# A selective state-space scan whose input term is formed on TensorE instead of VectorE

## What was changed

TensorE forms the finished term B x delta x in PSUM. The limbs of B and of delta x (nine products of three limbs each, for two pairs: 18 rows) are laid out in `um`, and a slot has 16 matmuls of 18 rows x 64 columns of weights (B) against 128 columns (delta x), in four row groups. VectorE no longer multiplies by B. The state is laid out anew, so that a half slot is four stretches of 256 columns, of which GpSimd decays 192 and VectorE 64. The products of A and delta take 128 rows (72 of them hold limbs, the others zeros) in place of 32. The limbs go through DRAM (`ud`, `ub`) and from there into `row` and `um`. The loops hold six periods instead of three; the storing of y is one group of five DMAs a chunk, and a copy of y (`yq`) falls away.

```diff
-C_STEP, Z_STEP, YQ_STEP, TR_STEP = 0, 2, 19, 23
+DV = 1
+
+C_STEP, Z_STEP, TR_STEP = 0, 2, 23
 CZ_STEP, ZA_STEP, ZL_STEP, P0_STEP, P1_STEP = 1, 3, 4, 8, 12
 DX_STEPS = (0, 2, 4, 7, 9, 11, 14, 16, 18, 21)
-Y_STEPS = (1, 3, 6, 8, 12, 14, 17, 19)
-EV_STEPS = (5, 10, 16, 21)
+Y_STEPS = (1, 3, 6, 8, 13, 15, 17, 20)
+EV_STEPS = (5, 10, 16, 22)
...
-        hb = [sb(f"h{k}", [128, T, PAIRS, HALF]) for k in range(3)]
-
-        row = [sb(f"row{k}", [128, 16, 2, COLS], BF16) for k in range(3)]
-        al = sb("al", [128, 3, 16, 128], BF16)
-        cz = [sb(f"cz{k}", [128, PAIRS // 2, 2, 48]) for k in range(3)]
+
+        hb = [sb(f"h{k}", [128, 4, T, 8, HALF]) for k in range(3)]
+
+        row = [sb(f"row{k}", [128, 16, COLS], BF16) for k in range(2)]
+        al = sb("al", [128, HALF, 128], BF16)
+
+        um = [sb(f"um{k}", [128, 3, HALF, T * 8], BF16) for k in range(2)]
+        cz = [sb(f"cz{k}", [128, PAIRS // 2, 4, 16]) for k in range(2)]
...
+        psX = ps("psX", [128, 2, 2, 512])
...
+        ub = nc.dram_tensor("ub", [2, 6, 2, 2, 128, T * 8], BF16, kind="Internal").ap()
+        ud = nc.dram_tensor("ud", [2, 3, 128, COLS], BF16, kind="Internal").ap()
+        alz = nc.dram_tensor("alz", [3, 128 * HALF * 128], BF16, kind="Internal").ap()
...
-            def rows_out(c, c0):
-
-                k = c0 % 3
-
+                at_c = snap(sp, c - FIRST[l])
+                if l == 1:
+                    there = snap(sp, c - (FIRST[1] - 1))
+                    sp.wait_ge(S["s_xin"], there)
+                else:
+                    there = snap(sp, c * 2 - (FIRST[2] - 1) * 2)
+                    sp.wait_ge(S["s_xq"], there)
+                src = xin[c0 % 3] if l == 1 else xq
+                sp.dma_start(x_dram[l][bass.ds(at_c, 1), :, :].rearrange("c p n -> (c p) n"), src[:]).then_inc(S["s_x1s"], 16)
+
+            def limbs_out(c, c0):
+
+                k, there = c0 % 2, snap(sp, c * 32 + 32)
                 sp.wait_ge(S["s_p2"], c + 1)
-                for r in LIMB9:
-                    if r % 3 == 0:
-                        sp.dma_start(row[k][r:128:16, :, :, :], d3[:, r // 3, :]).then_inc(s_row[k], 16)
-                    else:
-                        sp.dma_start(row[k][r:128:16, :, 0, :], d3[:, r // 3, zone]).then_inc(s_row[k], 16)
-
-            def store_y(c, c0, half, l):
-
-                at_t, there = [snap(sp, (c - FIRST[l]) * T + t) for t in range(T)], snap(sp, c * YG + (2 * half + 2))
+                for a in range(2):
+                    sp.dma_start(ud[k, :, :, 80 * a:80 * a + 80].rearrange("j n x -> n j x"), d3[:, a, 0, :, :]).then_inc(S["s_ud"], 16)
+                for a in range(2):
+                    sp.dma_start(ub[k, :, :, a].rearrange("q x n g -> n (q x) g"), d3[:, a, 1:3, :, :].rearrange("p q l (x g) -> p (q l x) g", x=2)).then_inc(S["s_us"], 16)
+                sp.wait_ge(S["s_ud"], there)
+                for j in range(3):
+                    src = ud[k, j].rearrange("(g e) x -> g (e x)", e=16).unsqueeze(0).broadcast_to([3, 8, 16 * COLS])
+                    sp.dma_start(row[k][24 * j:24 * j + 24, :, :], src).then_inc(s_row[k], 16)
+
+            def limbs_in(c, c0):
+
+                k, there, free = c0 % 2, snap(sp, c * 32 + 32), snap(sp, c * SLOTS - SLOTS)
+                sp.wait_ge(S["s_us"], there)
+                wait(sp, S["s_dxb"], free, (c0 - 1) * SLOTS)
+                for x in range(2):
+                    for r in LIMB9:
+                        j, i = r // 3, r % 3
+                        sp.dma_start(um[k][9 * x + r:128:32, x:3:2 - x, :, :],
+                                     ub[k, j:4 + i:3 + i - j, x].rearrange("q a (b n) g -> (a b) q (n g)", b=2)).then_inc(s_um[k], 16)
...
+                if ls[2] is not None:
+                    limbs_in(p + 1, p0 + 1)
                 if l is not None and l > 0:
                     store_x(c, c0, l)
                 if l is not None:
-                    rows_out(c, c0)
-                if ls[0] is not None:
-                    store_y(p - 1, p0 - 1, 0, ls[0])
+                    limbs_out(c, c0)
...
-                    t, es = s // 2, slice(32 * (s % 2), 32 * (s % 2) + 32)
-                    now = hb[k][:, t, :, es]
+                    t, es = s // 2, slice(256 * (s % 2), 256 * (s % 2) + 256 - HALF * DV)
+                    now = columns(hb[k])[:, :, t, es]
                     if t == 0:
-                        before = hb[(k + 2) % 3][:, T - 1, :, es]
+                        before = columns(hb[(k + 2) % 3])[:, :, T - 1, es]
                     else:
-                        before = hb[k][:, t - 1, :, es]
+                        before = columns(hb[k])[:, :, t - 1, es]
...
+            def decay(p, p0, k, s):
+                t, es = s // 2, slice(256 * (s % 2) + 256 - HALF * DV, 256 * (s % 2) + 256)
+                now = columns(hb[k])[:, :, t, es]
+                before = columns(hb[(k + 2) % 3])[:, :, T - 1, es] if t == 0 else columns(hb[k])[:, :, t - 1, es]
+                if s == 0:
+                    dve.wait_ge(S["s_exp"], p * STEPS + STEPS)
+                if t == 0 and p0 in FIRST:
+                    nc.vector.memset(now, 0.0).then_inc(S["s_v"], 1)
+                else:
+                    wait(dve, S["s_h"], p * SLOTS + (s - 1), p0 * SLOTS + s - 1)
+                    nc.vector.tensor_tensor(now, now, before, ALU.mult).then_inc(S["s_v"], 1)
...
+                if ls[1] is not None and DV:
+                    decay(p, p0, k, 0)
+                    decay(p, p0, k, 1)
                 for s in range(SLOTS):
-                    t, es = s // 2, slice(32 * (s % 2), 32 * (s % 2) + 32)
+                    t, es = s // 2, slice(256 * (s % 2), 256 * (s % 2) + 256)
                     if ls[1] is not None:
                         n = p * SLOTS + (s + 1)
 
+                        now = columns(hb[k])[:, :, t, es]
                         dve.wait_ge(S["s_dxb"], n)
-                        if s == 0:
-                            dve.wait_ge(S["s_bt"], p + 1)
-                        b_t = bt[k][:, t * PAIRS:(t + 1) * PAIRS].unsqueeze(1).broadcast_to([128, 32, PAIRS])
-                        nc.vector.tensor_tensor(psX[:, s % 2], psX[:, s % 2], b_t, ALU.mult).then_inc(S["s_m"], 1)
-
-                        now = hb[k][:, t, :, es]
-                        dve.wait_ge(S["s_m"], n)
+                        if DV:
+                            dve.wait_ge(S["s_v"], n)
                         dve.wait_ge(S["s_u"], n)
-                        nc.vector.tensor_tensor(now, now, psX[:, s % 2].rearrange("p e n -> p n e"), ALU.add).then_inc(S["s_h"], 1)
+                        nc.vector.tensor_tensor(now, now, psX[:, s % 2].rearrange("p a (x c) -> p (a x) c", x=2), ALU.add).then_inc(S["s_h"], 1)
+                        if s + 2 < SLOTS and DV:
+                            decay(p, p0, k, s + 2)
...
-            def dx_broadcast(c, c0, k, s):
-                t = s // 2
+            pe.wait_ge(S["s_w1"], 2)
+
+            def products(c, c0, s):
+
+                k, t, hf = c0 % 2, s // 2, s % 2
+                if s == 0:
+                    pe.wait_ge(s_um[k], halves(c, c0) * PRODUCTS)
                 wait(pe, S["s_h"], c * SLOTS + (s - 1), c0 * SLOTS + s - 1)
-                for v in (0, 1):
-                    q = 2 * (s % 2) + v
-                    r = slice(32 * q, 32 * q + 32)
-                    last = nc.tensor.matmul(psX[:, s % 2, 16 * v:16 * v + 16, :], sel[r, :], row[k][r, :, 1, t * PAIRS:(t + 1) * PAIRS],
-                                            start=True, stop=True)
+                for j in range(4):
+                    g = t * 8 + hf * 4 + j
+                    for r in range(4):
+                        a, b, rows = r // 2, r % 2, slice(32 * r, 32 * r + 18)
+                        out = psX[64 * b:64 * b + 64, hf, a, :].rearrange("p (x f) -> p x f", x=2)[:, :, HALF * j:HALF * j + HALF]
+                        last = nc.tensor.matmul(out, um[k][rows, 2, :, g], um[k][rows, 0:2, :, g], start=True, stop=True)
                 last.then_inc(S["s_dxb"], 1)
...
-            def delta_broadcast(c, c0, k, i, l):
-                q, j, ne = GROUPS[i]
+            def delta_broadcast(c, c0, i, l):
+                (q, j, ne), k = GROUPS[i], c0 % 2
                 if i == 0:
-                    pe.wait_ge(s_row[k], thirds(c, c0) * ROWS)
+                    pe.wait_ge(s_row[k], halves(c, c0) * ROWS)
                     if c0 in FIRST:
-                        pe.wait_ge(S["s_al"], 18 * 16 * (3 if l else 1))
+                        pe.wait_ge(S["s_al"], 16 * (l + 1))
                 if c0 > 0 or i >= 2:
                     pe.wait_ge(S["s_exp"], c * STEPS + (i - 1))
-                r = slice(32 * q, 32 * q + 32)
                 for v in range(ne):
-                    last = nc.tensor.matmul(psD[i % 2][:, v * COLS:(v + 1) * COLS], al[r, l, j + v, :], row[k][r, j + v, 0, :], start=True, stop=True)
```

(127 more changed lines are left out.)

118 lines of the change are left out of this document (61 added, 57 removed).

## What the kernel has to compute

```python
A = -jnp.exp(A_log)                                    # [64 channels e, 64 states n]
dbc = jnp.einsum('ble,ce->blc', x, W_dbc)
delta, Bm, Cm = jnp.split(dbc, [DT_RANK, DT_RANK + N_STATE], axis=-1)
delta = jax.nn.softplus(jnp.einsum('blr,er->ble', delta, W_dt) + b_dt)
dA = jnp.exp(delta[..., None] * A)
dBx = (delta * x)[..., None] * Bm[:, :, None, :]
# h[t] = h[t-1] * dA[t] + dBx[t]
y = jnp.einsum('blen,bln->ble', hs, Cm) + Dp * x
```

## The kernel as it stood

| | |
|---|---|
| median time, three runs | 8155.22 us |
| profiled execution | 8153.25 us, span 8151.5 us |
| TensorE (PE) busy | 7012.8 us, 86%, 43998 matmuls |
| VectorE (DVE) busy | 7214.7 us, 89% |
| ScalarE (ACT) busy | 4746.2 us, 58% |
| GpSimd (POOL) busy | 6165.6 us, 76% |
| granted TensorE clock, 40 slices | 9555555555555555555555555555555555565569 |
| DMA | 579385 packets, 221.95 MB, of them 361722 under 512 B |

### Its profile

The page is one execution under the profiler, slowest core; times in us unless marked ns, Lnnn a source line. Parts: engine busy times, 40 slices in busy tenths (PEclk is TensorE's granted clock), DMA queues, the critical chain, the costliest instruction groups (busy, mean ns, idle before and its releaser), DMA issues. The chain is left out here.

```text
span 8151.5 us, 154645 instructions
## 1 busy us (share of the span) xinstructions
PE 7012.8 (86%) x43998; PEld 2910.6 (36%) x43998; DVE 7214.7 (89%) x8001; ACT 4746.2 (58%) x10919; POOL 6165.6 (76%) x2676
## 2 busy tenths in 40 slices
PE   6888888888888888888888888888888888859979
PEld 2333333333333333333333333333333333236645
DVE  6999999999999999999999999999999999843358
ACT  5666666666666666666666666666666666523322
POOL 6888888888888888888888888888888888800000
PEclk9555555555555555555555555555555555565569
DMA  1011010010110101101111111111111111120000
GB/s 28 24 25 25 23 25 25 24 25 23 26 25 23 25 24 25 25 23 26 29 38 36 36 36 36 37 37 38 36 37 37 36 37 36 26 35 0 0 2 14
DMA packets 579385, 221.95 MB, mean 27 GB/s; under 512 B 361722, under 2 KB 579037, under 8 KB 579294
## 3 DMA queue, kind: packets, MB, share of 16 engines
q1 hardware_dynamic: 579294, 220.82, 10.9%
HBM read 56.87 MB, written 33.95 MB: 11 GB/s over the span
## 5 line engine op out<-in xcount | busy, mean ns | idle before, releaser
L266 POOL TENSOR_TENSOR h<-h 128x1024 f32<-128x1024 f32 x2624 | 6104.9, 2345 | 935.5 <-DVE h L303 791.1
L405 ACT ACTIVATE h<-psD 128x480 f32<-128x480 f32 (+1 forms) x6312 | 3526.0, 589 | 2182.2 <-PE psD L485 2160.7
L303 DVE TENSOR_TENSOR h<-h,psX 128x1024 f32<-128x1024 f32 x2630 | 3210.3, 1221 | 298.8 <-POOL h L266 211.1
L485 PE MATMUL psD<-row,al 32*128 32x160 bf16 x16832 | 2837.2, 317 | 466.3 <-ACT h L405 435.9
L298 DVE TENSOR_TENSOR psX<-psX,bt 128x1024 f32<-128x1024 f32 x2630 | 3221.0, 1225 | 13.1 <-issue 8.9
L497 PE MATMUL psC<-h,cz 128*32 128x320 f32 x16832 | 2628.4, 717 | 5.4 <-DVE h L303 3.0
L485 PEld LDWEIGHTS psD<-row,al 32*128 32x128 bf16 x16832 | 1386.0, 116 | 2050.5 <-ACT h L405 1683.7
L428 PE MATMUL psX<-row,sel 32*128 32x512 bf16 x5260 | 1530.4, 578 | 364.5 <-DVE h L303 330.8
L428 PEld LDWEIGHTS psX<-row,sel 32*128 32x128 bf16 x5260 | 268.5, 98 | 1901.9 <-DVE h L303 1147.5
L497 PEld LDWEIGHTS psC<-h,cz 128*32 128x32 f32 x16832 | 414.9, 137 | 514.3 <-issue 360.8
L702 POOL TENSOR_TENSOR hT<-hx,hT 128x352 f32 (+1 forms) x17 | 15.7, 925 | 668.6 <-ACT hx L921 668.6
(11 more groups left out here) (123 smaller groups left out, 3849.8 us busy)
## 6 DMA issues: line engine op xcount, KB each, us to landing
row<-d SPq DMA_DIRECT2D x789, 80.0 KB
row<-d SPq DMA_DIRECT2D x1578, 40.0 KB
y<-ysb SPq DMA_DIRECT2D x2630, 8.0 KB, 1.7
yld<-y SPq DMA_DIRECT2D x112, 160.0 KB, 2.4
xin<-xT_in SPq DMA_DIRECT2D x150, 80.0 KB, 1.8
xprev<-xT_in SPq DMA_DIRECT2D x75, 160.0 KB, 2.5
x<-xin SPq DMA_DIRECT2D x113, 80.0 KB, 2.2
xprev<-x SPq DMA_DIRECT2D x37, 160.0 KB, 2.5
```

Of the source, the lines that this page charges most:

```text
L266: nc.gpsimd.tensor_tensor(now, now, before, ALU.mult).then_inc(S["s_u"], 1)
L303: nc.vector.tensor_tensor(now, now, psX[:, s % 2].rearrange("p e n -> p n e"), ALU.add).then_inc(S["s_h"], 1)
L405: nc.scalar.activation(hb[ke][:, :, :, e0:e0 + ne].rearrange("p t n e -> p (t n) e"), psD[i % 2][:, 0:ne * COLS].rearrange("p (e c) -> p c ...
L485: last = nc.tensor.matmul(psD[i % 2][:, v * COLS:(v + 1) * COLS], al[r, l, j + v, :], row[k][r, j + v, 0, :], start=True, stop=True)
```

## On the chip

Slower: a run takes 31.8% more time than it did.

The changed kernel takes 10746.51 us (four runs, 10737.62 to 10752.51) against 8156.16 us before, measured together: a ratio of 1.3176, 95% interval 1.3153 to 1.3199. It is about a third slower, and outside the forecast range of 6150 to 7900 us.

The account below looks back on a forecast made before the run. VectorE bound the old chunk at about 27 us; with the clock risen, four evenly loaded engines would take about 21.5 us. 263 chunks give 5650 us, plus about 1050 unchanged: about 6700 us, range 6150 to 7900.

Parts of the forecast that it names:

- Step one: Product block on TensorE: 16 small matmuls with 16 weight loads, estimated 0.6 to 0.9 us per slot if four row groups overlap.
- Step two: TensorE's clock, mean 0.55 before: expected to rise for much of the time, putting TensorE below the other engines.
- Step three: TensorE's total: 25 to 28 us a chunk at the slow clock, 31 us with products over 1.3 us per slot.
- The strongest way to the other side: TensorE: clock stays low, small matmuls nearly one after another, over 1.3 us per slot; 31 us a chunk, 9200 us; slower 0.12.
- Step four: State-space part: four evenly loaded engines with handshakes take about 21.5 us a chunk, 263 chunks giving 5650 us.
- the two trips and their small pieces: Limbs through DRAM in 80-byte and 160-byte pieces, deltas perhaps late: 1 us a chunk, in the range's upper part.
- Their decays: GpSimd's decay falls from 2345 to 1760 ns; VectorE gains ten decays of 256 elements a chunk, 430 ns each.

## Looking back

### Why the prediction was wrong

The forecast was 6700 us; the kernel took 10746.5. It put VectorE, GpSimd and ScalarE at 17 to 18.5 us a chunk, and TensorE at 25 to 28 at the low clock and below the others at a higher one. TensorE was busy 33.6 us a chunk, mostly at the low clock.

**The main cause.** A product matmul streams 128 columns of `um` that lie 80 bytes apart. Streamed like that, a block of 512 columns per row group takes 1.31 us, whether it is 16 matmuls or four; with as many columns read one behind the other (other elements of the same tile) it takes 0.64 us at the low clock and 0.41 at the full one. With only this operand read contiguously the changed kernel went from 10746.5 to 8545.3 us; with the weights contiguous too, to 8493.0 us. So about 2250 of the 2590 us that the change lost hang on how the operands of these matmuls are read, 2201 of them on the streamed one. TensorE was busy 94% of the first layer, so its time is the kernel's.

**How a slower block becomes 2250 us.** There are two parts, read from the groups' busy time per chunk with strided and with contiguous operands. The products themselves fell from 13.1 to 4.4 us. The other matmuls, unchanged in number and shape, fell too: the outputs from 9.9 to 6.7 us and A times delta from 11.1 to 8.3 us, as the granted clock rose from 0.54 to 0.83. TensorE's busy time fell from 33.6 to 18.7 us a chunk, and the chunk from 35.8 to 27.8, the rest being a new wait.

**Step one, the size of the product block.** The forecast put it at 0.6 to 0.9 us, an estimate whose nearest row was the pair of old copies (578 ns each, side by side). It was 1.31 us. The old copies read their columns in stretches of 32 elements one behind the other; here every column is 40 elements from the next. The Trainium skill, "SBUF — State Buffer", section "Door 1: The DMA port swizzle", says that accesses to SBUF run at full rate when consecutive ones fall into the same 16-byte line, at least two to a line, and pay for each crossing to a new line; it puts the reach that costs nothing at 8 elements for bf16. The runs here agree in direction: every element of the 80-byte steps is in another line, and the block took 1.31 us against 0.64 at the low clock. Steps in between weren't tried.

**Step two, the clock.** The forecast expected the clock to rise for much of the time, because A times delta now fills 128 rows and because the old kernel's last slices, whole-array matmuls, had been granted 0.9. The second ground was misread: only the very last slice was at 0.9, the four before it at 0.5 to 0.6. The first was right as far as it goes: in the kernel before, this edit alone took the mean clock from 0.55 to 0.73. In the changed kernel the clock stayed at 0.54, although TensorE was busy 94% of the time and those matmuls had their 128 rows. Exchanging the strided reads for contiguous ones raised it to 0.83. So the busier kernel had the lower clock, and a busy share alone didn't tell here what clock would be granted. That the slow streaming between the dense blocks held the clock down is shown by the exchange; how it does so isn't. The strided block itself gained nothing from the full clock. The changed kernel's timeline (start us, us) has the same block twice, once ahead of six psD matmuls at the full clock (0.59 us) and once ahead of six at the low one (0.98 us). The last two lines are windows over the two blocks, with the granted clock third from the end:

```profile
2014.11 1.31 PE L500 MATMUL psX<-um 18*64 18x128 bf16 x16
2015.36 0.59 PE L554 MATMUL psD<-row,al 128*128 128x160 bf16 x6
...
2021.05 1.31 PE L500 MATMUL psX<-um 18*64 18x128 bf16 x16
2022.30 0.98 PE L554 MATMUL psD<-row,al 128*128 128x160 bf16 x6
...
2014.00:2015.00 1.00, 1.00 (x20) 0.72 (x16) 0.87 (x3) 0.46 (x2) 1.00 (x2) 1.00 0.22 67
...
2021.00:2022.00 1.00, 1.00 (x20) 0.73 (x16) 0.39 (x1) 0.31 (x1) 1.00 (x1) 0.50 0.26 56
```

It is 1.31 us both times.

**Step three, the sum for the rest of TensorE.** The strongest way to the other side was called: a clock that stays low and over 1.3 us a slot. It named 31 us of TensorE a chunk and 9200 us. The clock and the 1.3 us came true, but TensorE was busy 33.6 us and the chunk took 35.8. Its mechanism, small matmuls and weight loads nearly one after another, was not it either: four wide matmuls in place of 16 gave 10735.3 us, no change. So the 1.3 us was met by luck.

What was left out is in the other groups. 31 us less ten blocks of 1.3 leaves 18 us for the outputs, A times delta and the small matmuls. Their groups measured 9.9 + 11.1 + 2.3 = 23.3 us; counted once where records overlap at their ends, TensorE was busy 21.7 us a chunk with them. They had not grown: in the kernel before, it was busy 21.8 us a chunk with the same groups (2445.9 us in 112.1 chunks) and 23.1 with the copies of delta x as well. The copies' records come to 5.8 us a chunk, but only 1.3 of them ran beside nothing, and 18 us is about what is left when all 5.8 are taken off. The rest lay beside A times delta, as the timeline of the kernel before shows:

```profile
2001.10 0.61 PE L428 MATMUL psX<-row,sel 32*128 32x512 bf16 x2
2001.11 1.00 PE L485 MATMUL psD<-row,al 32*128 32x160 bf16 x6
```

So taking the copies away freed little, and the products, which ran after and before the others and not beside them, came on top nearly whole: 11.8 of their 13.1 us.

**Step four, four evenly loaded engines at 21.5 us a chunk.** No run came near. With the strided reads gone, a chunk of the first layer took 27.8 us, and TensorE waited 6.0 us of them for delta's limbs from DRAM (652 us in 109 times), where the forecast had allowed 1 us. Issuing those three DMAs a period earlier did not help the whole (8676.4 us: 26.6 us a chunk in the first layer, but 31.6 instead of 28.9 in the later ones): then the products' limbs were late, and in the first layer the queue spent 23.8 of 26.8 us issuing, 9.8 of them on the 18 pieces of `um`. The forecast had counted the two trips and their small pieces, and not the queue's time per issue, about 0.55 us for each of these 18. So even without the strided reads the kernel was 4% slower than the one before; that the queue is what holds it there is the likely reading and was not isolated.

**What was right, and what was sized wrong beside the path.** VectorE and GpSimd stopped being the bound. Their decays cost more than reckoned: GpSimd's 2028 ns for 768 elements (1760 forecast) and VectorE's 688 ns for 256 (430 forecast). VectorE's timeline shows its decay at 0.42 to 0.43 us where GpSimd had been idle until then, at 0.80 us where GpSimd was in the midst of its own decays, and at 2.04 us for the second of the two at the start of a chunk, which runs beside GpSimd's first. This can have cost little here: TensorE waited 13.5 of 3000 us for VectorE.

**The 128 rows.** Filling them takes that overlap away, too. In the kernel before, with the rows filled and nothing else changed, the time went from 8153.6 to 8265.7 us, 1.4% more. That is a small part of the outcome, with the higher clock already in it.

### What to carry to other kernels

Before counting columns, look at how the streamed operand lies in memory. Here steps of 40 bf16 elements more than doubled a block and steps of one did not; steps in between weren't tried. The layout that gives contiguous columns has to be weighed against what its transfers cost, for every matmul that reads it. If a matmul group gets slower at the same column count, the clock can add to the loss in everything around it (here 8.7 us a chunk in the products came with 6.0 in the unchanged outputs and A times delta), so compare the durations of unchanged groups first. Before taking a group off an engine's sum, look whether it stood on top of the others or beside them. And count the DMA queue's issues per period in us, as one does for an engine.

### What the runs showed of the hardware

- 80-byte steps in the streamed bf16 operand: 2.4 ns a column in each of four row groups (1.25 us for 512), at either clock; contiguous, the block's start to the next block's start is 0.57 us at the low clock and 0.34 to 0.35 at the full one.
- Strided weight loads of 64 columns with contiguous streaming: 0.69 instead of 0.41 us for 16 matmuls at the full clock.
- Eighteen rows in each of four row groups, 64 output columns each: 16 matmuls of 128 columns or four of 512 made the same block time, 1.31 us strided and, contiguous, 0.64 at the low clock and 0.41 at the full one.
- In the changed kernel TensorE was busy for 94% of 3000 us at a mean granted clock of 0.54; with contiguous operands it was busy for 67% at 0.83.
- In the kernel before, filling 128 rows instead of 32 in A times delta took the mean clock of the same stretch from 0.55 to 0.73.
- A VectorE multiply of 256 float32 elements, both inputs in SBUF, took 0.43 us where GpSimd had just been idle, 0.80 us in the midst of GpSimd's multiplies, and 2.04 us beside the first of GpSimd's multiplies in a chunk, 0.3 us after its start.
